# One exponential on three engines for layer 2's probabilities, and new seams around the layers of a one-core transformer kernel

## The chip, the cores and the metric

The kernel runs on one core of a Trainium2 chip (trn2). The metric is the device time of one execution in microseconds (us); the median of three runs before is 2788.23 us. The engines are PE (TensorE, matmuls), DVE (VectorE), ACT (ScalarE), POOL (GpSimd) and SP (SyncE, which only issues DMAs here). Each runs its own program in order and waits on semaphores for the others.

## The reference

Eight sequences of 512 tokens, width 512, 16 heads of 32, float32 throughout. Two residual layers, each followed by a layer norm:

```
x = layernorm(x + attention_lora(x))          # layer 1: q, k, v with a LoRA each, rope, causal softmax, output projection with a LoRA
h = rmsnorm(x, ln1_w);  attn = attention(h)   # layer 2: causal softmax attention
mod = 0.1 * tanh(attn @ A)                    # attn is only needed through A: 16 columns
g = rmsnorm(x, ln2_w)
gate = silu(g @ W_in.T + mod * (g @ A) @ B)
x = layernorm(x + (x + (gate * (g @ W_up.T)) @ W_down.T))
```

Since layer 2's attention is only used through a product with 16 columns, the kernel folds those into the values: layer 2's values have 16 columns a head, layer 1's 32.

## The kernel before

All matrix products run in a reduced float32 type (fp32r) whose inputs are split into a high part and the rest (hi and lo), so that a product is three passes: hi·hi, hi·lo, lo·hi. The kernel is one program in this order: layer 1's attention over the eight batches, a seam, layer 2's attention over the eight batches (this part also applies layer 1's output projection and layer norm to the batch that comes next), and the MLP in two sweeps of 2048 hidden columns.

Each attention layer loops over batches `b`, four groups `g` of four heads, and twelve slots (`UNITS`). A slot handles a unit `k`: one head and one third of its causal score matrix, 512 or 384 columns wide (`KEY_MAJOR`, `WIDTH`). The order of the work is written out by hand, per engine and slot; there is no scheduler. In a slot of layer 2:

- PE computes the transposed scores of unit s (`score_t_unit`, lines 264 to 276), the product of the probabilities of unit s−2 with the values (`pv_unit`, lines 296 to 313; hi and lo part alternate, the last pass after a piece of other work), scores of the next group for the row maximum (`score_unit`, line 190), and projections for the next group or batch (lines 2034 to 2084).
- ACT takes two exponentials of the unit from PSUM (`exp_unit`): line 284 writes the probabilities rounded to fp32r into SBUF (the hi part), line 285 the full ones back into the PSUM bank.
- DVE subtracts the one from the other (`lo_unit`, line 292) into the lo part. It also takes row maxima (line 204) and turns them into the shift of the softmax (lines 215, 217), splits projections (line 1866), and in group 1's slots 9 to 11 and group 2 does the layer norm of the next batch (lines 1815 to 1860).
- POOL, in layer 2, adds the two halves of each finished group (`merge`, line 1547), multiplies by the inverse of the softmax sums and adds up the groups (`weigh`, lines 1553 to 1568), and does some subtractions of splits (`attn_chunk`, line 1572, `adapter`, lines 1577 and 1579) and half of the rows of the rms norm (line 1584).

The transposed scores sit in two PSUM banks. `score_t_unit` of unit s waits until `lo_unit` of unit s−2 has read the bank (`lo_done`). The probabilities sit in a ring of three in layer 2.

SP's queue carries the loads and the moves between partitions: the stacks of q and k that the scores are computed from, the gather of a finished group (lines 584 to 586), which waits for the copies out of PSUM (`pv_copy`, line 321), and in layer 1's last batch the weights of layer 2. In layer 1's prologue SP sends the LoRA rows (`send_b`, `send_low`, lines 549 and 555). Each layer is a `Block` of its own: at its end all engines meet before the next block's programs begin. Layer 2's begins with `project_out(0)` (lines 2034 and 2039): layer 1's output projection for batch 0.

## Time and profile before

| | |
|---|---|
| runs | 2783.12, 2788.23, 2791.11 us (median 2788.23) |
| profiled execution | 2783.5 us, of which the span in the profile is 2781.7 us |
| mean granted clock of PE | 0.979 of full speed |
| layer 1's attention | 0 to about 787 us |
| the seam | about 787 to 853 us |
| layer 2's attention | about 853 to 1670 us, with batches of about 104 us |
| MLP | to the end, PE busy throughout |

In the profile, a line such as L292 is a line of the kernel before; PE is the matmul pipeline and PEld its weight loads; names with a_ and b_ belong to layers 1 and 2. "Idle before" counts the time that an engine stood still ahead of an instruction, and the name behind the arrow is what ended it. The granted clock is given as a share of 2.4 GHz.

### The profile page before, as it was taken

Reading aid. Unit: us, or ns where it says so; the run is one execution under the profiler, and the core shown is the slowest. Engines: PE = TensorE matmul, PEld = TensorE weight load, DVE = VectorE, ACT = ScalarE, POOL = GpSimd, SP = SyncE. Lnnn points to the kernel's source line nnn. Section 1 sums busy time; section 2 is a strip of 40 time slices with the busy share of each in tenths; the row PEclk is TensorE's granted clock in tenths of the full one; section 3 lists DMA queues with packets and bytes.
Section 4 is the critical chain, followed back from the end, with each engine's and each line's share of the span. In section 5 each row is a group of like instructions: output and inputs, shape, how many; then the busy total and the mean of one; then the engine's idle time right before and its main releaser. Section 6 shows DMA issues by size and latency. Waiting matters only on the chain.

```text
span 2781.7 us, 40963 instructions
## 1 busy us (share of the span) xinstructions
PE 2626.3 (94%) x13584; PEld 2016.5 (72%) x13584; DVE 1598.4 (57%) x4345; ACT 1327.0 (48%) x2739; POOL 661.8 (24%) x531
## 2 busy tenths in 40 slices
PE   7999999999878999999999889999999999999998
PEld 5777777777556667666666647888888888888886
DVE  6777777777747778788787774222222433333333
ACT  4777777777724666666666674111111321111111
POOL 4555565566321222222222221000000000000000
PEclk9999999999879999999999979999999999999999
DMA  6566666665635664555554544111111311111100
GB/s 153 113 142 145 148 131 141 146 142 128 159 97 121 127 128 109 128 129 110 129 132 103 129 84 162 47 47 47 47 47 47 115 47 47 47 47 47 47 30 31
DMA packets 174634, 276.44 MB, mean 99 GB/s; under 512 B 29556, under 2 KB 53876, under 8 KB 173940
## 3 DMA queue, kind: packets, MB, share of 16 engines
q1 hardware_dynamic: 171508, 260.57, 39.5%
q0 software_dynamic: 2304, 12.58, 1.3%
q8 instruction: 90, 1.47, 0.2%
q10 hardware_dynamic: 640, 1.05, 0.1%
q14 instruction: 92, 0.75, 0.1%
HBM read 97.03 MB, written 42.99 MB: 50 GB/s over the span
## 4 chain that ended last, share of the span: by engine, by line
PE 54%; DVE 9%; issue 3%; DMA 2%; ACT 2%; SPq 1%; POOL 1%; DVEq 0%; ACTq 0%; POOLq 0%
PE b_lin_ps L2542 13%; PE b_scores_ps L2553 13%; PE b_pv_ps L2523 6%; PE b_scores_t_ps L2523 6%; PE b_lin_ps L2071 5%; PE b_pv_ps L309 2%; DVE b_prob L292 2%; DVE b_junk L204 2%; PE b_scores_t_ps L273 2%; PE b_lin_ps L2034 2%; PE b_scores_ps L190 2%; DMA b_k_stack<-b_k_split 1%; PE b_lin_ps L2548 1%; PE b_scores_ps L2018 1%; ACT b_scores_t_ps L285 1%
## 5 line engine op out<-in xcount | busy, mean ns | idle before, releaser
L292 DVE TENSOR_TENSOR a_prob<-a_scores_t_ps,a_prob 128x384 fp32r<-128x384 f32 (+1 forms) x384 | 225.4, 593 | 139.1 <-ACT a_scores_t_ps L285 137.6
L284 ACT ACTIVATE b_prob<-b_scores_t_ps 128x384 fp32r<-128x384 f32 (+1 forms) x384 | 201.5, 525 | 215.2 <-PE b_scores_t_ps L275 194.8
L292 DVE TENSOR_TENSOR b_prob<-b_scores_t_ps,b_prob 128x384 fp32r<-128x384 f32 (+1 forms) x384 | 226.1, 593 | 102.4 <-ACT b_scores_t_ps L285 101.9
L284 ACT ACTIVATE a_prob<-a_scores_t_ps 128x384 fp32r<-128x384 f32 (+1 forms) x384 | 202.0, 526 | 154.8 <-PE a_scores_t_ps L275 129.9
L309 PE MATMUL a_pv_ps<-a_prob,a_value 128*65 128x512 f32 (+3 forms) x1024 | 273.4, 336 | 0.2 <-DVE a_prob L292 0.2
L309 PE MATMUL b_pv_ps<-b_prob,b_value 128*33 128x512 f32 (+3 forms) x1024 | 271.1, 333 | 0.2 <-DVE b_prob L292 0.2
L204 DVE CUSTOM_DVE_ANT_0 b_junk<-b_scores_ps,spare 128x512 bf16<-128x512 f32 (+3 forms) x512 | 226.8, 483 | 61.1 <-PE b_scores_ps L190 59.1
L204 DVE CUSTOM_DVE_ANT_0 a_junk<-a_scores_ps,spare 128x512 bf16<-128x512 f32 (+3 forms) x512 | 226.6, 483 | 24.8 <-PE a_scores_ps L190 22.7
L2486 DVE TENSOR_TENSOR b_res<-b_scores_ps,b_first_gate 128x512 f32<-128x512 f32 x64 | 44.2, 691 | 331.5 <-PE b_scores_ps L2553 331.5
L2486 DVE TENSOR_TENSOR stage<-b_scores_ps,b_junk 128x512 f32<-128x512 f32 x64 | 44.3, 692 | 327.9 <-PE b_scores_ps L2553 327.9
L1117 PE MATMUL a_lin_ps<-x_split,w_split 128*128 128x512 f32 x768 | 216.8, 397 | 1.3 <-DVE w_split L911 1.0
L273 PE MATMUL b_scores_t_ps<-b_q_stack,b_k_stack 114*128 114x512 f32 (+3 forms) x512 | 157.1, 348 | 52.6 <-DVE b_prob L292 49.8
L2071 PE MATMUL b_lin_ps<-b_h_split,w_split 128*128 128x512 f32 x768 | 201.3, 398 | 1.9 <-ACT b_h_split L1667 1.2
L285 ACT ACTIVATE a_scores_t_ps<-a_scores_t_ps 128x384 f32<-128x384 f32 (+1 forms) x384 | 201.5, 525 | 0.0
L285 ACT ACTIVATE b_scores_t_ps<-b_scores_t_ps 128x384 f32<-128x384 f32 (+1 forms) x384 | 200.8, 523 | 0.0
L273 PE MATMUL a_scores_t_ps<-a_q_stack,a_k_stack 114*128 114x512 f32 (+3 forms) x512 | 153.0, 340 | 35.3 <-DVE a_prob L292 32.0
L273 PEld LDWEIGHTS b_scores_t_ps<-b_q_stack,b_k_stack 114*128 114x128 f32 x512 | 93.6, 194 | 110.9 <-DVE b_prob L292 92.5
L2071 PEld LDWEIGHTS b_lin_ps<-b_h_split,w_split 128*128 128x128 f32 x768 | 141.0, 190 | 36.3 <-ACT b_h_split L1667 1.6
L1117 PEld LDWEIGHTS a_lin_ps<-x_split,w_split 128*128 128x128 f32 x768 | 139.7, 190 | 31.1 <-DVE w_split L911 2.0
L2406 ACT ACTIVATE b_junk<-b_lin_ps 128x512 f32<-128x512 f32 x64 | 38.3, 598 | 244.0 <-PE b_lin_ps L2548 244.0
L2406 ACT ACTIVATE b_first_gate<-b_lin_ps 128x512 f32<-128x512 f32 x64 | 38.3, 598 | 241.1 <-PE b_lin_ps L2548 241.1
L273 PEld LDWEIGHTS a_scores_t_ps<-a_q_stack,a_k_stack 114*128 114x128 f32 x512 | 92.5, 195 | 81.1 <-DVE a_prob L292 65.9
(315 smaller groups left out, 5897.4 us busy)
## 6 DMA issues: line engine op xcount, KB each, us to landing
a_q_stack<-a_q_split SPq DMA_DIRECT2D x192, 128.0 KB, 3.6
a_k_stack<-a_k_split SPq DMA_DIRECT2D x192, 128.0 KB, 3.6
b_q_stack<-b_q_split SPq DMA_DIRECT2D x192, 128.0 KB, 3.2
b_k_stack<-b_k_split SPq DMA_DIRECT2D x192, 128.0 KB, 3.7
spare<-h_t SPq DMA_DIRECT2D x16, 1024.0 KB, 6.2
stage<-in_x_t SPq DMA_DIRECT2D x8, 1024.0 KB, 6.4
a_sum_hi<-a_pv_raw SPq DMA_DIRECT2D x32, 256.0 KB, 3.8
spare<-a_pv_raw SPq DMA_DIRECT2D x32, 256.0 KB, 4.0
```

What stands on the lines that cost most here:

```text
L204: last = dve.tensor_tensor_reduce(at.junk[:, k % 2, col:col + width], at.scores_ps[:, k % 2, col:col + width], rowmask[:, SEQ - width:SEQ] ...
L273: pe.matmul(at.scores_t_ps[:, k % 2, col:col + width], key[0:STACK_ROWS, h, kt * P:kt * P + P], q[0:STACK_ROWS, h, kt * P:SEQ], start=(i = ...
L284: act.activation(at.prob_hi[:, k % at.ring, 0:w], at.scores_t_ps[:, k % 2, 0:w], ACT.Exp, scale=SCALE)
L285: act.activation(at.scores_t_ps[:, k % 2, 0:w], at.scores_t_ps[:, k % 2, 0:w], ACT.Exp, scale=SCALE).then_inc(at.exp_done, 1)
L292: dve.tensor_tensor(at.prob_lo[:, k % at.ring, 0:w], at.scores_t_ps[:, k % 2, 0:w], at.prob_hi[:, k % at.ring, 0:w], ALU.subtract).then_in ...
L309: mm = pe.matmul(at.pv_ps[0:at.vcols, h % 2, kt * P:SEQ], at.value[:, kt, g * GH + h, :], prob[:, k % at.ring, col:col + width], start=(kt ...
L1117: mm = pe.matmul(lin_ps[:, bank, :], w_split[i][:, w, c, g * P:g * P + P], x_split[:, a, c, :], start=(x == 0), stop=False)
L2071: mm = pe.matmul(lin_ps[:, i, :], qk_split[i][:, w, c, g * P:g * P + P], h_split[:, a, c, :], start=(x == 0), stop=(x == 3 * KC - 1))
L2486: dve.tensor_tensor(self.product[bank], self.up_ps[:, bank, :], self.gate[bank], ALU.mult).then_inc(self.product_done, 1)
L2523: mm = pe.matmul(self.down_ps[t], self.product_split[kt % 2][:, a, t * P:t * P + P], self.w_down[kt][:, w, :], start=(kt == 0 and i == 0), ...
L2542: pe.matmul(self.gate_ps[:, bank, :], self.w_in_up[ft][:, w, c * 2 * P:c * 2 * P + P], self.h_split[run.pair][:, a, c, :], start=(c == 0 a ...
L2553: mm = pe.matmul(self.up_ps[:, bank, :], self.w_in_up[ft][:, w, c * 2 * P + P:(c + 1) * 2 * P], self.h_split[run.pair][:, a, c, :], start= ...
```

## The change

Part one, layer 2's probabilities. ACT takes one exponential (`exp_once`) from PSUM into a float32 tile in SBUF (two tiles that alternate, `first_gate` and a row of `spare`). DVE copies it to fp32r (`hi_unit`), POOL subtracts (`rest_unit`). Transposed scores wait for the exponential of two units before, not for the subtraction; the value products take the hi passes first and wait for the rest only before the first lo pass. POOL's program in layer 2 is now slot by slot: twelve rests a group, the merge in slot 5 and the weighing in slot 9 (group 0) or 10. `attn_chunk` and two of the four rms-norm rows (`h_rows`) go from POOL to DVE.

Part two, layer 1's prologue. ACT issues the DMAs of the LoRA rows instead of SP, the third weight's hi part comes after the first two projections, and its lo part is made on POOL.

Part three, the seams. In layer 1's last batch, SP issues the loads of `wo2` and `low_a` and `send_out_b` a group later, behind the gather. The residual of batch 0 is loaded at the end of layer 1 into a tile that both layers share, and PE computes the main passes of the first two tiles of `project_out(0)` (24 matmuls) at the end of layer 1.

```diff
@@ score_t_unit
-    at_least(pe, at.lo_done, n * UNITS + k - 1)
+    at_least(pe, at.exp_done if at.hi_done else at.lo_done, n * UNITS + k - 1)
...
+def exp_once(act, at, b, g, k):
+    u, w = number(b, g) * UNITS + k, WIDTH[k % 3]
+    act.wait_ge(at.score_t_ready, u + 1)
+    at_least(act, at.pv_done, u + 1 - at.ring)
+    at_least(act, at.lo_done, u - 1)
...
+    act.activation(exponentials(at, b, g, k)[:, 0:w], at.scores_t_ps[:, k % 2, 0:w], ACT.Exp,
+                   scale=SCALE).then_inc(at.exp_done, 1)
+
+def hi_unit(dve, at, b, g, k):
+    u, w = number(b, g) * UNITS + k, WIDTH[k % 3]
+    dve.wait_ge(at.exp_done, u + 1)
+    dve.tensor_copy(at.prob_hi[:, k % at.ring, 0:w], exponentials(at, b, g, k)[:, 0:w]).then_inc(at.hi_done, 1)
+
+def rest_unit(pool, at, b, g, k):
+    u, w = number(b, g) * UNITS + k, WIDTH[k % 3]
+    pool.wait_ge(at.hi_done, u + 1)
+    pool.tensor_tensor(at.prob_lo[:, k % at.ring, 0:w], exponentials(at, b, g, k)[:, 0:w],
+                       at.prob_hi[:, k % at.ring, 0:w], ALU.subtract).then_inc(at.lo_done, 1)
@@ pv_unit
-    pv = PV_PASSES[j]
+    pv = sorted(PV_PASSES[j], key=lambda p: p[3]) if at.hi_done else PV_PASSES[j]
     for kt, col, width, part in pv[passes]:
         if (kt, col, width, part) == pv[0]:
-            pe.wait_ge(at.lo_done, n * UNITS + k + 1)
+            pe.wait_ge(at.hi_done if at.hi_done else at.lo_done, n * UNITS + k + 1)
...
+        if at.hi_done and (kt, col, width, part) == next(p for p in pv if p[3] == 1):
+            pe.wait_ge(at.lo_done, n * UNITS + k + 1)
@@ layer 1, SP, last batch
+                if last and g == 3:
+                    send_out_b()
+                    for c in range(KC):
+                        sp.dma_start(rope_stage[c], wo2[:, c, :]).then_inc(out_in, 16)
+                    sp.dma_start(a_full[:, :, :], low_a).then_inc(out_in, 16)
...
                 if last and g == 2:
                     sp.wait_ge(w_ready, 3 * KC + 3 * KC)
                     sp.dma_start(x_stage[:, :, :], attn_hbm[:, :, 0:SEQ]).then_inc(w_in[0], 16)
-                    send_out_b()
-                    for c in range(KC):
-                        sp.dma_start(rope_stage[c], wo2[:, c, :]).then_inc(out_in, 16)
-                    sp.dma_start(a_full[:, :, :], low_a).then_inc(out_in, 16)
@@ layer 1, SP, end
             send_out_low()
+            sp.wait_ge(merged, BATCH * GROUPS)
+            sp.dma_start(both.res[:, :, :], x[0:SEQ, :].rearrange("(t p) d -> p t d", p=P)).then_inc(w_in[2], 16)
             store(BATCH - 1, GROUPS - 1)
+            sp.wait_ge(w_in[2], 80)
+            sp.wait_ge(low_made, BATCH + 3)
@@ layer 1, POOL, prologue
+            pool.wait_ge(w_ready, 2 * KC)
+            for c in range(KC):
+                pool.wait_ge(w_hi, 2 * KC + c + 1)
+                pool.tensor_tensor(w_split[2][:, 1, c, :], w_stage[2][c], w_split[2][:, 0, c, :],
+                                   ALU.subtract).then_inc(w_ready, 1)
@@ layer 1, PE, end
             low_out()
             output_times_a()
+            pe.wait_ge(low_ready, BATCH + 1)
+            for bank in range(2):
+                for y in range(3 * KC):
+                    c, (w, a) = y // 3, PASSES[y % 3]
+                    mm = pe.matmul(lin_ps[:, bank, :], x_split[:, a, c, bank * P:bank * P + P], w_split[0][:, w, c, :],
+                                   start=(y == 0), stop=False)
+                mm.then_inc(low_made, 1)
@@ layer 2, POOL
+            def step(b, g):
...
+                for slot in range(UNITS):
+                    if slot > 0:
+                        rest_unit(pool, at, b, g, slot - 1)
+                    elif not first:
+                        rest_unit(pool, at, *group(b, g, -1), UNITS - 1)
+                    if slot == 5 and not first:
+                        merge(*group(b, g, -1))
...
+                    if slot == 7 and g == 3 and has(b, 2):
                         adapter(b + 2)
-                    if not (isinstance(b, int) and b == 0 and g == 0):
+                    if slot == (9 if g == 0 else 10) and not first:
                         weigh(*group(b, g, -1))
@@ layer 2, DVE
+                    if g == 3 and 4 <= slot < 4 + KC and has(b, 2):
+                        attn_chunk(b + 2, slot - 4)
...
                     if g == 2 and not last:
+                        if slot == 0:
+                            h_rows(b + 1, 2)
+                            h_rows(b + 1, 3)
@@ layer 2, PE, project_out
+                    if y < 3 * KC and b == 0 and t < 2:
+                        continue
```

POOL's order in layer 2, around the weighing of a batch's last group. Before (`late` holds the gathered sums: 1547 merges, 1553 to 1568 weigh):

```order
L1547 TENSOR_TENSOR b_late<-b_late 64x512 [waits b_gathered]
L1553 TENSOR_TENSOR b_late<-b_late 64x512 [waits b_inverse_in,b_merged]
L1560 TENSOR_TENSOR b_late<-b_late 64x512 [waits b_added,b_normalised]
L1566 CAST b_low_split<-b_late 64x512 [waits b_low_stacked,b_z_out,b_mod_made,b_added]
L1568 TENSOR_TENSOR b_low_split<-b_late,b_low_split 64x512 [waits b_out_hi]
```

Nothing of the running group's probabilities stands between these rows. Now (327 is the rest of a unit, 1614 the merge, 1620 to 1635 the weighing):

```order
L1614 TENSOR_TENSOR b_late<-b_late 64x512 [waits b_gathered]
L327 TENSOR_TENSOR b_prob<-spare,b_prob 128x384 [waits b_hi_done]
L327 TENSOR_TENSOR b_prob<-b_first_gate,b_prob 128x512 [waits b_hi_done]
L327 TENSOR_TENSOR b_prob<-spare,b_prob 128x384 [waits b_hi_done]
L327 TENSOR_TENSOR b_prob<-b_first_gate,b_prob 128x384 [waits b_hi_done]
L1620 TENSOR_TENSOR b_late<-b_late 64x512 [waits b_inverse_in,b_merged]
L1627 TENSOR_TENSOR b_late<-b_late 64x512 [waits b_added,b_normalised]
L1633 CAST b_low_split<-b_late 64x512 [waits b_low_stacked,b_added]
L1635 TENSOR_TENSOR b_low_split<-b_late,b_low_split 64x512 [waits b_out_hi]
L327 TENSOR_TENSOR b_prob<-spare,b_prob 128x512 [waits b_hi_done]
L327 TENSOR_TENSOR b_prob<-b_first_gate,b_prob 128x384 [waits b_hi_done]
```

The merge and the weighing stand between rests of units of the running group; the rests of units 9 and 10 (the last two rows) come after the four instructions of the weighing.

ACT's order in layer 1's prologue. Before (766 makes the hi parts of weights, 809 copies projections out of PSUM):

```order
L803 ACTIVATE a_low_split<-a_lin_ps 48x512 [waits a_low_made]
L766 ACTIVATE w_split<-a_rope_in 128x512 [waits a_wk_in]
L766 ACTIVATE w_split<-a_rope_turned 128x512
L766 ACTIVATE w_split<-a_rope_out 128x512
L766 ACTIVATE w_split<-a_sum_hi 128x512
L766 ACTIVATE w_split<-spare 128x512 [waits a_wv_in]
L766 ACTIVATE w_split<-a_inverse_all 128x512
L766 ACTIVATE w_split<-spare 128x512 x2
L809 ACTIVATE a_rope_in<-a_lin_ps 128x512 [waits a_lin_ready0]
L809 ACTIVATE a_rope_in<-a_lin_ps 128x512 [waits a_lin_ready1]
```

All of the third weight comes ahead of the copies, and no DMA is among these rows. Now, with the same names (819 is the former 766, 862 the former 809):

```order
L856 ACTIVATE a_low_split<-lin_ps 48x512 [waits a_low_made]
L819 ACTIVATE w_split<-a_rope_in 128x512 [waits a_wk_in]
L819 ACTIVATE w_split<-a_rope_turned 128x512
L819 ACTIVATE w_split<-res 128x512
L819 ACTIVATE w_split<-a_sum_hi 128x512
L924 DMA low_rows<-a_low_split 16x3x512 [waits a_low_ready]
L924 DMA low_rows<-a_low_split 16x3x512 x2
L862 ACTIVATE a_rope_in<-lin_ps 128x512 [waits a_lin_ready0]
L862 ACTIVATE a_rope_in<-lin_ps 128x512 [waits a_lin_ready1]
L819 ACTIVATE w_split<-spare 128x512 [waits a_wv_in]
```

The DMAs of the low rows are issued by ACT, and the third weight stands behind the two copies of projections.

## Rows read from the trace of the kernel before

**Rows 1.** The page, part 1: busy us (share of the span) and instructions of each engine.

```profile
PE 2626.3 (94%) x13584; PEld 2016.5 (72%) x13584; DVE 1598.4 (57%) x4345; ACT 1327.0 (48%) x2739; POOL 661.8 (24%) x531
```

**Rows 2.** Windows: busy us (count) of each engine; granted PE clock, DMA share, GB/s.

```profile
787.00:800.00 13.00, 6.15 (x15) 4.85 (x16) 1.58 (x7) 0.90 (x4) 7.79 (x6) 0.50 0.55 176
957.00:1578.00 621.00, 578.43 (x3335) 421.00 (x3335) 494.81 (x1439) 402.87 (x864) 157.32 (x126) 1.00 0.56 120
1578.00:1670.00 92.00, 75.74 (x363) 46.19 (x363) 67.84 (x177) 64.19 (x140) 21.83 (x21) 0.83 0.47 99
```

**Rows 3.** PE's waits, 957 to 1578 us, then 1195 to 1240: us in total, times, longest.

```profile
PE b_scores_t_ps L273 <- DVE b_prob L292: 32.5, 58, 1.4
...
PE b_scores_t_ps L273 <- DVE b_prob L292: 3.7, 6, 1.4
```

**Rows 4.** Groups by line, 880 to 1650 us: busy, mean ns, idle before.

```profile
L292 DVE TENSOR_TENSOR b_prob<-b_scores_t_ps,b_prob 128x384 fp32r<-128x384 f32 x356 | 209.3, 592 | 90.7 <-ACT b_scores_t_ps L285 90.4
L284 ACT ACTIVATE b_prob<-b_scores_t_ps 128x384 fp32r<-128x384 f32 x356 | 186.8, 525 | 205.3 <-PE b_scores_t_ps L275 186.1 <-PE b_pv_ps L309 18.4
...
L1557 POOL COPY b_late<-b_late 64x512 f32<-64x512 f32 x8 | 5.0, 623 | 0.5
```

**Rows 5.** Single lines, whole run: ns min/median/max, first and last start.

```profile
L717 POOL TENSOR_TENSOR a_q_split<-a_rope_out,a_q_split x31: 1271/1292/1737, 46.7 to 720.8; 128x512 fp32r<-128x512 f32 x31
...
L903 DVE CAST eye<-a_rope_out x1: 219/219/219, 19.5 to 19.5; 128x128 fp32r<-128x128 f32 x1
...
L215 DVE TENSOR_SCALAR b_shift<-b_rowmax x32: 174/343/1311, 844.2 to 1646.1; 128x16 fp32r<-128x16 f32 x32
...
L928 DVE TENSOR_TENSOR x_split<-stage,x_split x18: 685/1297/1500, 7.7 to 621.3; 128x512 fp32r<-128x512 f32 x18
```

**Rows 6.** Timeline, batch 4, end of group 0: start us, us, engine, line.

```profile
1284.74 1.29 POOL L1553 TENSOR_TENSOR b_late<-b_late 64x512 f32<-64x512 f32 x1 [4.46 <-DMA b_late<-softmax_sums]
...
1287.06 0.54 DVE L292 TENSOR_TENSOR b_prob<-b_scores_t_ps,b_prob 128x384 fp32r<-128x384 f32 x1
...
1288.15 1.28 POOL L1568 TENSOR_TENSOR b_low_split<-b_late,b_low_split 64x512 fp32r<-64x512 f32 x1
...
1290.26 0.70 PE L309 MATMUL b_pv_ps<-b_prob,b_value 128*33 128x512 f32 x2
```

**Rows 7.** Timeline, batch 3, ends of groups 2 and 3.

```profile
1240.23 0.69 DVE L292 TENSOR_TENSOR b_prob<-b_scores_t_ps,b_prob 128x512 fp32r<-128x512 f32 x1 [1.32 <-ACT b_scores_t_ps L285]
...
1243.50 0.54 PE L309 MATMUL b_pv_ps<-b_prob,b_value 128*33 128x384 f32 x2
...
1265.74 0.69 DVE L292 TENSOR_TENSOR b_prob<-b_scores_t_ps,b_prob 128x512 fp32r<-128x512 f32 x1 [4.02 <-ACT b_scores_t_ps L285]
...
1268.70 0.54 PE L309 MATMUL b_pv_ps<-b_prob,b_value 128*33 128x384 f32 x2
```

**Rows 8.** Timeline, batch 3, end of group 1.

```profile
1214.96 0.45 PE L273 MATMUL b_scores_t_ps<-b_q_stack,b_k_stack 114*128 114x256 f32 x2 [0.70 <-DVE b_prob L292]
...
1217.64 1.30 DVE L1850 TENSOR_SCALAR stage<-b_res,b_mean_var,b_inv_root 128x512 f32<-128x512 f32 x2
...
1219.46 0.44 PE L273 MATMUL b_scores_t_ps<-b_q_stack,b_k_stack 114*128 114x384 f32 x1 [1.41 <-DVE b_prob L292]
```

**Rows 9.** Timeline, POOL's multiply beside a DVE instruction of 16 columns.

```profile
921.65 1.27 POOL L1553 TENSOR_TENSOR b_late<-b_late 64x512 f32<-64x512 f32 x1 [6.97 <-DMA b_late<-softmax_sums]
921.76 1.20 DVE L215 TENSOR_SCALAR b_shift<-b_rowmax 128x16 fp32r<-128x16 f32 x1
```

**Rows 10.** Timeline of PE: prologue, end of layer 1, start of layer 2.

```profile
26.46 1.22 PE L1124 MATMUL a_lin_ps<-low_rows 128*128 128x512 f32 x2 [3.78 <-DMA low_rows<-a_low_split]
...
771.15 0.69 PE L273 MATMUL a_scores_t_ps<-a_q_stack,a_k_stack 114*128 114x384 f32 x1 [4.56 <-DVE a_prob L292]
...
793.85 5.46 PE L2034 MATMUL b_lin_ps<-w_split,x_split 128*128 128x512 f32 x12 [6.88 <-PEq L430]
...
799.54 3.07 PE L2034 MATMUL b_lin_ps<-w_split,x_split 128*128 128x512 f32 x12
```

More of the change, by code:

```diff
@@ L1038, in _ @@
             constants()
-            weights(2)
             for i in range(2):
@@ L1593, in _ @@
             pool.memset(at.value[:, :, :, 2 * RANK:2 * RANK + 1].bitcast(F32), 1.0).then_inc(at.ones_set, 1)
-            pool.wait_ge(vw_made, 2)
-            for t in range(2, TT):
-                normalise_tile(0, t)
-            for c in range(KC):
-                attn_chunk(1, c)
-            adapter(1)
-            def body(b):
-                for g in range(GROUPS):
-                    if g == 2 and has(b, 1):
-                        for t in range(2, TT):
-                            normalise_tile(b + 1, t)
-                    if is_last(b) and g == 0:
+            adapter(1)
+            def step(b, g):
+                last = is_last(b)
+                first = isinstance(b, int) and b == 0 and g == 0
+                for slot in range(UNITS):
[5 more added lines that the diff above has]
+                        merge(*group(b, g, -1))
+                    if slot == 7 and last and g == 0:
                         pool.wait_ge(x1_out, BATCH * 16)
@@ L1611, in body @@
                             mlp.load_weights(pool, k)
-                    if is_last(b) and g == 2:
+                    if slot == 3 and last and g == 2:
                         for pair in range(2):
                             pool.wait_ge(at.stacked[pair], BATCH * GROUPS * 96)
+                        pool.wait_ge(at.lo_done, (BATCH * GROUPS - 2) * UNITS + 3)
                         mlp.clear(pool)
-                    if not (isinstance(b, int) and b == 0 and g == 0):
-                        merge(*group(b, g, -1))
-                    if g == 3 and has(b, 2):
-                        for c in range(KC):
-                            attn_chunk(b + 2, c)
+                        pool.wait_ge(rows_zeroed, zeroed_before + 4)
+                    if slot == 7 and g == 3 and has(b, 2):
                         adapter(b + 2)
-                    if not (isinstance(b, int) and b == 0 and g == 0):
+                    if slot == (9 if g == 0 else 10) and not first:
                         weigh(*group(b, g, -1))
+            def body(b):
+                for g in range(GROUPS):
+                    step(b, g)
             batches(pool, body, 2)
+            rest_unit(pool, at, BATCH - 1, GROUPS - 1, UNITS - 1)
             for k in range(2, 4):
@@ L1966, in _ @@
             dve.wait_ge(vw_made, 2)
-            for t in range(2):
+            for t in range(TT):
                 h_rows(0, t)
@@ L1986, in _ @@
             projected(0, 1, 1)
+            for c in range(KC):
+                attn_chunk(1, c)
             low(1)
```

94 lines of the change are left out of this document (56 added, 38 removed).

## The prediction, made before the changed kernel had run

> **What bounds the kernel now.** I began with the page: PE is busy for 94% of the span and POOL, the least used engine, for 24% [rows 1]. The profiled execution took 2783.5 us, 4.7 under the median of the three runs (2788.23); the sum below is made against it, and 4.7 is added at the end. About 0.3%, some 8.4 us, is what a measurement of this kernel can tell from no change.
>
> Then the windows. From 957 to 1578 us lie six batches of layer 2, 103.5 us each [rows 2]. PE is busy for 578.43 of the 621 us at a granted clock of 1.00, so at most 42.6 us, 7.1 a batch, can come out of this stretch by removing PE's waits, unless PE gets less work, and the change gives it the same matmuls there. The wait list of the same stretch names nearly all of it: 32.5 us before the transposed scores of line 273, for the subtraction of line 292 [rows 3]. That is 5.4 a batch. 3.7 of it lie between 1195 and 1240 us, the end of group 1 and the start of group 2 of batch 3. The wait is not DVE's duration alone: a unit passes two exponentials (525 ns each) and a subtraction (592) [rows 4] before its PSUM bank is free.
>
> **What layer 2 gives.** The second exponential goes: 0.525 us of ACT in each of 384 units. ACT is not what PE waits for, except through that chain. The scores of unit s+2 now wait for the one exponential of unit s, so the 5.4 us may go. On DVE a subtraction of 592 ns becomes a cast. No cast of 128x512 between these types stands in the trace: the nearest is 128x128 in 0.219 us, the upper bound the subtraction it replaces; I take 0.42 for 512 columns and 0.35 for 384. The new subtraction on POOL takes 1.29 us for 128x512 by the nearest row [rows 5]; for 384 columns between 0.97 (in proportion) and 1.29. I take 1.01, a little over the proportion, as if some of the time were fixed: on average 1.10 a unit, 13.2 a group.
>
> **What layer 2 takes.** Those twelve subtractions stand in POOL's program in order with the merge and the weighing, and PE's second pass of each unit's values waits for them. Before, nothing that PE needed soon stood behind a weighing. So I place POOL's chain at the times of the old schedule, group by group.
>
> *Group 0.* The weighing has four instructions; from 1284.74 to the end of the last (1288.15 + 1.28) it takes 4.69 us. DVE reaches unit 8's subtraction at 1287.06 [rows 6]; a cast there, some 0.3 earlier since two shorter ones precede, ends at 1287.1. Unit 8's rest ends at 1288.1, the weighing at 1292.8, unit 9's rest (1.29) at 1294.1. PE started that unit's second pass about 0.3 after 1290.26. Stall: **3.6 us**.
>
> *Groups 2 and 3.* Here two instructions (2.65 with the gap, as the first two of group 0) stand between the rests of units 9 and 10. The old subtraction of unit 9 starts at 1240.23; one exponential less, its cast starts 0.59 earlier. Adding 0.42, 1.29, 2.65 and 1.01 gives 1245.0, against a second pass about 0.2 after 1243.50 [rows 7]: **1.3 us**. The same sum from 1265.74 gives 1270.5 against 1268.9: **1.6 us**.
>
> *Group 1 into 2.* DVE is saturated by the layer norm's short instructions, and two rows of it (h_rows, 1.30 for two) come over from POOL. Below: the waits of 0.70 and 1.41 us [rows 8] go, −2.1. Above: POOL's chain there (rest, multiply, copy, rest: 1.29 + 1.29 + 0.62 + 1.01, the copy by [rows 4]) stands wholly in DVE's way, 4.2, and the two rows add 1.3: +5.5. I take the middle, **+1.7**.
>
> Why POOL should hold up DVE at all: a 128x16 instruction of DVE that takes 174 ns at its least [rows 5] took 1.20 us when it started 0.11 us after a POOL multiply (921.65 + 1.27) [rows 9], that is, until that one had ended; DVE's subtraction with both inputs in SBUF takes 0.685 at least and 1.297 in the median of layer 1, where POOL works beside it [rows 5]. The casts of the change read SBUF and write SBUF beside POOL's subtractions. No row shows a cast next to a POOL instruction, so the forecast charges this only in group 1. The Trainium skill (SBUF — State Buffer, "Who interferes with whom") states that VectorE and GpSimd share a port pair as an exclusive lock for whole instructions, that casts in two-port modes take it, and so do instructions with two SBUF inputs; this speaks against the change, and the two rows agree for a scalar operation and for two SBUF inputs. By it the sum would be the third rival's instead of mine.
>
> Other edits: the four subtractions of attn_chunk move to DVE (0.685 each alone) in group 3's slots 4 to 7; DVE sat idle 4.02 us before 1265.74 [rows 7], which hides them; without that cover they cost 2.7. The merge moves behind the rest of unit 4; its data comes around slot 5 in the old order too, so nothing; if the gather is late, unit 5's rest is late with it.
>
> Sum per batch: 3.6 + 1.7 + 1.3 + 1.6 = 8.2, minus the waits that lie elsewhere (5.4 − 3.7 = 1.7): **+6.5**, for batches 0 to 6 **+45**. The last batch (92 us [rows 2]) has a group without projections where cast and rest may run in series: between 0 and 12 (a rest each for twelve units); I take **+4**.
>
> **The seams.** *Prologue:* PE waited 3.78 us at 26.46 for the rows that SP sent [rows 10]; ACT now sends them earlier, but POOL's four subtractions (4 × 1.29) run beside the rope on DVE. Between −3.8 and +1: **−1.5**. *End of layer 1:* a wait of 4.56 us at 771.15; the gather that came before it was queued behind loads on SP, which now follow it [rows 10]. Between −4.6 and 0: **−4**. *Between the layers:* PE idles 6.88 us before 793.85, then runs twelve matmuls in 5.46 and twelve in 3.07 us [rows 10]. These 8.5 us now start at about 787.7 and end at 796.2, or at 798.6 if all run at the first dozen's pace (the stretch's granted clock is 0.5, 1.2 GHz [rows 2]), 2.4 to 4.8 after the old start: between −6.1 and −3.7: **−4.5**. The second layer's other engines start those 2.4 to 4.8 us later, with PE busy meanwhile. Together −10.
>
> **Total** 45 + 4 − 10 = +39: 2783.5 + 39 + 4.7 = **2828 us**.
>
> **Rivals.**
> *POOL's line is hidden.* ACT has 25 us a batch less (48 × 0.525); after a stall nothing is late behind it, and a stall may only take the place of one that would have come. Then 5.4 × 7 = 38 and the seams' 10 go: 2740, or 2760 if half of the waits stay. It decides at the weighing: if a rest of 384 columns takes 0.7 us or less, or the weighing's input comes late enough that POOL does it in its idle time, units 9 and 10 meet PE. For it: PE's idle time is 32.5 us of precisely the chain that is shortened. Against: POOL has 13.2 + 4.7 + 1.3 = 19.2 us in a group of some 26 (103.5 / 4), in line. Chance 0.30.
> *POOL delays but doesn't block DVE.* The group 1 term falls to −2.1, so 2.7 a batch, +19 + 4 − 10 = +13: 2801. If the seams give all of their bounds (14.5) and the groups 2 or more, it is within 0.3%. Chance 0.12, a third of it within.
> *DVE is blocked everywhere.* Group 1 costs 5.5 (+3.8) and group 0 some 0.8 more, since unit 8's cast waits for a POOL instruction: 4.6 × 7 = +32, so 2860. Chance 0.10.
> *The clock falls.* A stretch with waits shows 0.83 [rows 2], batch 7's; the middle batches show 1.00. Stalls of 3.6 us could bring that into them: 15 to 40 us more, an estimate from 0.83 over a few us per batch: 2843 to 2868. Chance 0.08.
> *Gains and stalls cancel.* 2780 to 2796. Chance 0.08.
> The forecast itself: 0.32, with its own range of 2800 to 2860.
>
> **How the numbers follow.** Slower: 0.32 + 0.08 + 0.10 + 0.08 = 0.58; same: 0.04 + 0.08 = 0.12; faster 0.30. The range reaches from 2745 (inside the hidden case, below which the full gain lies) to 2885 (the blocked case with the last batch's upper bound): 0.85 or so, less what no case holds. Since both signs hold much, the likeliest case's own range stands above.
>
> **What would show it.** Right: in the middle batches the wait list leads with PE's values (the second pass) waiting for POOL's rest, 5 to 9 us a batch, at the end of group 0 above all; batches of about 110 us; DVE's casts with a median near 0.4 and a tail to 1.3 us. Wrong: batches of 98 to 100 us, waits for POOL under 2 us a batch, or rests of 384 columns well under 1 us. For the seams: no 4.56 us wait near 771, and PE busy between 788 and 796.

## The result, and the profile after

The changed kernel takes 2890.27 us (median of 4 runs, 2886.19 to 2892.40) against 2786.74 for the kernel before, run beside it: a ratio of 1.0371, 95% interval 1.0358 to 1.0384, so 103.5 us slower. I had forecast 2828, with a range that ended at 2885, and gave slower a chance of 0.58. The direction was right and so was the first place; the size was not.

The page of the kernel after, parts 1 and 5 (columns as in the rows above; line 346 is the former 309, line 276 the former 273, 327 is POOL's new subtraction):

```profile
span 2890.6 us, 40962 instructions
...
PE 2666.2 (92%) x13584; PEld 2041.0 (71%) x13584; DVE 1617.2 (56%) x4385; ACT 1177.1 (41%) x2355; POOL 1046.3 (36%) x875
...
L346 PE MATMUL b_pv_ps<-b_prob,b_value 128*33 128x512 f32 (+3 forms) x1024 | 304.7, 348 | 124.2 <-POOL b_prob L327 103.8
...
L327 POOL TENSOR_TENSOR b_prob<-spare,b_prob 128x384 fp32r<-128x384 f32 x186 | 211.0, 1135 | 203.1 <-DVE b_prob L321 203.0
...
L276 PE MATMUL b_scores_t_ps<-b_q_stack,b_k_stack 114*128 114x512 f32 (+3 forms) x512 | 150.2, 335 | 1.4 <-ACT b_junk L314 1.2
```

POOL went from 24% to 36% [rows 1]. The wait before the transposed scores, 32.5 us of the kernel before in six batches alone [rows 3], is 1.4 us now in all eight: that part of the change does what it says. In its place PE waits 124.2 us before the value products, 103.8 of them for POOL.

The two profiled executions, 2892.4 and 2783.5 us, are 108.9 us apart. 104 of these lie in layer 2; the other 4.9 lie just behind it (a last wait of 2.66 us for POOL at 1777 us, then twelve matmuls in 4.60 us that took 2.93 before). Windows over layer 2, first of the kernel before, then of the one after, the latter with its six middle batches and with two stretches that I come back to:

```profile
853.00:1669.00 816.00, 749.86 (x4250) 537.40 (x4248) 641.91 (x1851) 532.60 (x1141) 199.92 (x162) 0.98 0.55 118
```

```profile
853.00:1773.00 920.00, 785.41 (x4249) 559.26 (x4247) 656.34 (x1889) 383.52 (x758) 581.85 (x503) 0.94 0.49 105
964.00:1669.00 705.00, 608.51 (x3338) 439.13 (x3335) 505.23 (x1473) 290.72 (x575) 441.09 (x383) 0.95 0.50 106
989.00:1025.00 36.00, 33.08 (x156) 23.05 (x156) 22.47 (x70) 11.51 (x22) 18.33 (x17) 0.86 0.36 69
1109.00:1141.00 32.00, 29.03 (x156) 20.74 (x156) 22.43 (x70) 11.51 (x22) 18.40 (x17) 1.00 0.39 77
```

Layer 2 begins at 853 us in both. It lasts 816 us before and 920 after. PE's idle time rises from 66.1 (816 − 749.86) to 134.6 us (920 − 785.41), so **68.5 us are waits**. PE's busy time rises by 35.6 us for the same matmuls, with the mean granted clock at 0.94 instead of 0.98: **35.6 us are the clock**. For the six middle batches: idle 96.5 us, 16.1 a batch, where it was 7.1 [rows 2]; busy 608.51 instead of 578.43, 5.0 a batch. Together 14.0 a batch, and (705 − 621) / 6 is 14.0. Of the remaining 20 the first batch has 7 and the last 13.

That the busy time is the clock's is seen in the last two rows: the same 156 matmuls of a group 1, of batch 1 and of batch 2, take 33.08 us where the stretch was granted 0.86 and 29.03 at 1.00. The lower level is 0.5, 1.2 GHz; the middle batches of the kernel before never fell to it [rows 2].

PE's waits in the six middle batches (us in total, times, longest):

```profile
PE b_pv_ps L346 <- POOL b_prob L327: 70.6, 74, 3.1
PE b_pv_ps L346 <- DVE b_prob L321: 14.0, 11, 1.8
PE b_scores_ps L2092 <- POOL b_b_split L1641: 3.8, 5, 0.8
PE lin_ps L2160 <- DVE b_q_split L1933: 3.7, 5, 0.7
```

And the timeline at the end of group 0 of batch 2, the place that the forecast put first:

```profile
1104.16 1.02 POOL L327 TENSOR_TENSOR b_prob<-b_first_gate,b_prob 128x384 fp32r<-128x384 f32 x1 [0.29 <-DVE b_prob L321]
...
1105.13 1.28 POOL L1620 TENSOR_TENSOR b_late<-b_late 64x512 f32<-64x512 f32 x1
...
1106.10 0.60 DVE L321 CAST b_prob<-spare 128x512 fp32r<-128x512 f32 x1 [2.02 <-ACT spare L314]
...
1106.50 1.35 POOL L1627 TENSOR_TENSOR b_late<-b_late 64x512 f32<-64x512 f32 x1
...
1107.91 0.60 POOL L1633 CAST b_low_split<-b_late 64x512 fp32r<-64x512 f32 x1
...
1108.59 1.25 POOL L1635 TENSOR_TENSOR b_low_split<-b_late,b_low_split 64x512 fp32r<-64x512 f32 x1
...
1109.81 1.26 POOL L327 TENSOR_TENSOR b_prob<-spare,b_prob 128x512 fp32r<-128x512 f32 x1
...
1111.12 0.42 PE L346 MATMUL b_pv_ps<-b_prob,b_value 128*33 128x512 f32 x1 [3.12 <-POOL b_prob L327]
...
1111.18 0.49 ACT L314 ACTIVATE spare<-b_scores_t_ps 128x384 f32<-128x384 f32 x1 [3.99 <-POOL b_prob L327]
```

The cast of unit 9 is done at 1106.7. Its rest could start then; POOL has begun the weighing at 1105.13, right behind the rest of unit 8, and reaches it at 1109.81. PE waits 3.12 us. The last row is a link that I had not counted: the exponential of unit 11 waits 3.99 us for the same rest, because there are only two tiles for the exponentials. So a late rest also delays ACT. What that link costs is seen further down, in `spread_hi_act`: little.

### The profile page after: what moved, and what is told of

The parts are those of the page before. It is cut to its first block, busy times and chain, and to the rows that moved or that the text cites. A ratio compares the mean times of both kernels' runs of the same rounds, so it can differ in the third digit from the quotient of the medians.

```text
span 2890.6 us, 40962 instructions
## 1 busy us (share of the span) xinstructions
PE 2666.2 (92%) x13584; PEld 2041.0 (71%) x13584; DVE 1617.2 (56%) x4385; ACT 1177.1 (41%) x2355; POOL 1046.3 (36%) x875
## 3 DMA queue, kind: packets, MB, share of 16 engines
q8 instruction: 90, 1.47, 0.2%
## 4 chain that ended last, share of the span: by engine, by line
PE 52%; DVE 7%; POOL 6%; issue 4%; ACT 1%; DMA 1%; SPq 0%; DVEq 0%; POOLq 0%; ACTq 0%
PE lin_ps L2618 12%; PE b_scores_ps L2629 12%; PE b_pv_ps L2599 6%; PE b_scores_t_ps L2599 6%; PE lin_ps L2147 5%; POOL b_prob L327 4%; PE b_pv_ps L346 3%; PE lin_ps L2110 2%; PE b_scores_ps L193 2%; DVE b_prob L321 2%; DVE b_junk L207 1%; PE b_scores_t_ps L276 1%; POOL b_late L1620 1%; POOL b_late L1627 1%; PE lin_ps L2624 1%
## 5 line engine op out<-in xcount | busy, mean ns | idle before, releaser
L346 PE MATMUL b_pv_ps<-b_prob,b_value 128*33 128x512 f32 (+3 forms) x1024 | 304.7, 348 | 124.2 <-POOL b_prob L327 103.8
L327 POOL TENSOR_TENSOR b_prob<-spare,b_prob 128x384 fp32r<-128x384 f32 x186 | 211.0, 1135 | 203.1 <-DVE b_prob L321 203.0
L327 POOL TENSOR_TENSOR b_prob<-b_first_gate,b_prob 128x384 fp32r<-128x384 f32 (+1 forms) x192 | 216.6, 1128 | 135.7 <-DVE b_prob L321 135.7
L346 PEld LDWEIGHTS b_pv_ps<-b_prob,b_value 128*33 128x33 f32 x1024 | 108.6, 120 | 171.7 <-POOL b_prob L327 144.4
L2562 DVE TENSOR_TENSOR res<-b_scores_ps,b_first_gate 128x512 f32<-128x512 f32 x64 | 44.2, 691 | 331.1 <-PE b_scores_ps L2629 331.1
L1178 PE MATMUL lin_ps<-x_split,w_split 128*128 128x512 f32 x768 | 216.4, 396 | 1.7 <-DVE w_split L973 1.1
L2147 PE MATMUL lin_ps<-b_h_split,w_split 128*128 128x512 f32 x768 | 203.7, 402 | 2.0 <-ACT b_h_split L1727 1.2
L314 ACT ACTIVATE spare<-b_scores_t_ps 128x384 f32<-128x384 f32 x186 | 97.9, 526 | 238.3 <-POOL b_prob L327 129.0
L314 ACT ACTIVATE b_first_gate<-b_scores_t_ps 128x384 f32<-128x384 f32 (+1 forms) x192 | 101.4, 528 | 212.5 <-PE b_scores_t_ps L278 124.9
L2147 PEld LDWEIGHTS lin_ps<-b_h_split,w_split 128*128 128x128 f32 x768 | 143.6, 193 | 35.4 <-ACT b_h_split L1727 1.6
L1178 PEld LDWEIGHTS lin_ps<-x_split,w_split 128*128 128x128 f32 x768 | 139.5, 190 | 31.0 <-DVE w_split L973 2.2
```

Source lines behind the costliest of these rows:

```text
L327: pool.tensor_tensor(at.prob_lo[:, k % at.ring, 0:w], exponentials(at, b, g, k)[:, 0:w], at.prob_hi[:, k % at.ring, 0:w], ALU.subtract).th ...
L346: mm = pe.matmul(at.pv_ps[0:at.vcols, h % 2, kt * P:SEQ], at.value[:, kt, g * GH + h, :], prob[:, k % at.ring, col:col + width], start=(kt ...
L1178: mm = pe.matmul(lin_ps[:, bank, :], w_split[i][:, w, c, g * P:g * P + P], x_split[:, a, c, :], start=(x == 0), stop=False)
L2147: mm = pe.matmul(lin_ps[:, i, :], qk_split[i][:, w, c, g * P:g * P + P], h_split[:, a, c, :], start=(x == 0), stop=(x == 3 * KC - 1))
```

## The experiments

Ten kernels were run, in three sessions with the kernel before beside them (its medians: 2788.15, 2788.59 and 2787.72 us).

**The seams alone, and without the prologue.** `seams_only` undoes everything on layer 2's probabilities; `seams_no_prologue` also undoes the prologue.

```diff
@@ seams_only: layer 2 as before
-                    exp_once(act, at, b, g, slot)
+                    exp_unit(act, at, b, g, slot)
-                        hi_unit(dve, at, b, g, slot - 1)
+                        lo_unit(dve, at, b, g, slot - 1)
@@ seams_no_prologue, besides
             low(0)
-            weights(1)
-            act.wait_ge(low_ready, 1)
...
+            for n in range(1, 3):
+                weights(n)
```

> The change without its part on layer 2's probabilities (prologue, end of layer 1 and seam between the layers as changed; layer 2 as before). Theory A (the loss is POOL's line of subtractions and weighings, which PE's value products wait for, with the clock that falls in such waits): all of the loss is gone, and the time is that of before within 0.3% (2780 to 2795), since the traces show layer 2 starting 0.7 us earlier only. Rival C (a good part comes from the seams, through what they leave for layer 2): 2800 us or more.

> As the run before, with the prologue of before. The traces show layer 1's first transposed scores 4.3 us later and its third group 6.4 us later with the changed prologue. If the prologue costs that, this is 4 to 7 us faster than the kernel with all seams (2774 to 2784). If it was only made up by other waits, the same.

Measured: 2789.09 us, ratio 0.9997 (0.9987 to 1.0006); and 2784.03, ratio 0.9989 (0.9979 to 0.9998). The seams cost and gain nothing in sum, and the prologue takes away what the rest of the seams gives, some 4 to 5 us (3.9 between the means, 5.1 between the medians; the two intervals overlap). The traces agree: layer 1's first transposed scores start at 61.05 us in `seams_only` and at 56.0 in `seams_no_prologue`. What stands in the way is seen in the timeline of the kernel after:

```profile
26.32 0.73 PE L1185 MATMUL lin_ps<-low_rows 128*128 128x512 f32 x2 [3.96 <-DMA low_rows<-a_low_split]
...
28.61 1.49 POOL L795 TENSOR_TENSOR w_split<-spare,w_split 128x512 fp32r<-128x512 f32 x1 [17.45 <-ACT w_split L819]
...
28.87 1.77 DVE L1036 TENSOR_TENSOR a_rope_turned<-a_rope_turned,res 128x512 f32<-128x512 f32 x1
30.06 1.74 POOL L795 TENSOR_TENSOR w_split<-a_inverse_all,w_split 128x512 fp32r<-128x512 f32 x1
30.68 1.67 DVE L1039 TENSOR_TENSOR res<-res,a_rope_turned 128x512 f32<-128x512 f32 x1
```

DVE's products and sums of the rope, 0.68 and 0.69 us before, take 1.77 and 1.67 beside POOL's four subtractions of weights, and those take 1.5 to 1.7 rather than 1.29. The wait for the LoRA rows is still there (3.96 us against 3.78 [rows 10]) although ACT issued their DMAs itself: it issued the low row at 16.76 us, where SP had done so at 17.03, so hardly earlier.

At the end of layer 1 the 4.56 us wait near 771 us [rows 10] is gone; the longest one there is 1.63 us in `seams_no_prologue`. Between the layers the gain is in the trace too. In `seams_no_prologue` (timeline of PE) the two dozen matmuls run before the second layer starts, as I had worked out:

```profile
784.78 7.83 PE L1233 MATMUL lin_ps<-w_split,x_split 128*128 128x512 f32 x24 [0.18 <-DVE a_low_split L963]
794.44 0.70 PE L2064 MATMUL lin_ps<-low_rows 128*128 128x512 f32 x2 [1.83 <-PEq L432]
795.70 4.60 PE L2059 MATMUL lin_ps<-w_split,x_split 128*128 128x512 f32 x12 [0.55 <-DVE res L1838]
```

**Who issues the rows.** `rows_by_act` is `seams_no_prologue` with one half of the prologue: ACT issues the DMAs, the weights are split as before.

```diff
... (the rows of b are sent by ACT too)
-            for n in range(1, 3):
-                weights(n)
+            weights(1)
+            act.wait_ge(low_ready, 1)
+            for r, part in enumerate((0, 0, 1)):
+                act.dma_start(low_stack[RANK * r:RANK * (r + 1), :, :].bitcast(F32),
+                              low_split[:, part, :].bitcast(F32)).then_inc(low_stacked, 16)
+            weights(2)
```

> The seams without the prologue, but with ACT issuing the DMAs of the LoRA rows; the third weight is split on DVE and ahead of the projections as before. If the prologue's loss is POOL's four subtractions beside DVE's rope (DVE's subtractions and products of 0.69 us took up to 1.78 there), the first transposed scores of layer 1 start at 56.8 us as before (plus or minus 1), 2780 to 2788 us; if it is ACT's issuing, at 60 us or later and 2787 to 2792.

Measured: 2786.81 us, ratio 0.9998 (0.9989 to 1.0007); layer 1's first transposed scores at 57.6 us. They start at 56.0 in `seams_no_prologue` and at 61.05 in `seams_only`; layer 2's first start at 849.9, 848.1 and 855.4. The first expectation is met. The times can't tell the two halves of the prologue apart (0.9989, 0.9998 and 0.9997, intervals that overlap); by the traces, one of each kernel, POOL's subtractions beside the rope are the larger part of the loss. Whether ACT's issuing costs 1 us or nothing stays open.

**Layer 2 alone.** The complement of `seams_only`.

```diff
@@ the kernel before, with exp_once, hi_unit, rest_unit, POOL's new order and the moves to DVE
-                    exp_unit(act, at, b, g, slot)
+                    exp_once(act, at, b, g, slot)
```

> The kernel before with layer 2's probabilities as changed and no other edit. Theory A: the whole loss, 2885 to 2895 us. Rival C: 2840 to 2870.

Measured: 2891.13 us, ratio 1.0366 (1.0350 to 1.0382). All of the loss is here; rival C falls.

**The weighing cut up.** Each instruction of the weighing goes behind another rest.

```diff
-                    if slot == (9 if g == 0 else 10) and not first:
-                        weigh(*group(b, g, -1))
+                    start = 8 if g == 0 else 9
+                    if slot >= start and not first:
+                        weigh(*group(b, g, -1), (slot - start,))
```

> The change with POOL's weighing cut into its instructions, one after each of the rests of units 7 to 10 (group 0) or 8 and 9 (others), instead of all in one place. The work on every engine is the same. Theory A (PE waits for rests that stand behind a block of 2.6 to 4.7 us on POOL): the wait of 3.1 us at the end of group 0 falls under 1 us, those of 1.5 to 1.7 at the other weighings under 0.5, so 4 to 5 us a batch and some clock: 2840 to 2860 us. Rival (POOL is simply too busy, or the casts are late): no change, 2880 to 2895.

Measured: 2849.34 us, ratio 1.0221 (1.0206 to 1.0237): 41 us back with the same work on every engine. Windows and waits of its middle batches:

```profile
959.00:1640.00 681.00, 605.00 (x3388) 435.77 (x3387) 521.10 (x1497) 295.31 (x587) 452.39 (x390) 0.98 0.52 111
```

```profile
PE b_pv_ps L346 <- POOL b_prob L327: 44.4, 74, 1.5
PE b_pv_ps L346 <- DVE b_prob L321: 15.0, 17, 1.8
PE b_scores_ps L2190 <- POOL b_low_split L1632: 4.8, 6, 1.0
```

The longest wait falls from 3.1 to 1.5 us, the total for POOL from 70.6 to 44.4, and the clock rises from 0.95 to 0.98. So the block on POOL was a cause, and a late rest is paid for twice: as the wait, and in the clock. The wait at the end of group 0 fell under 1 us as expected (0.86 in batch 2); the others did not fall under 0.5: the longest, 1.5 us, lies at the end of a group 3. (The window holds 6.1 batches of 112 us each.) The new third row (0.8 us a batch) is PE's wait for the weighing's last instruction, which now comes later.

**The rounding on ACT.** ACT makes the hi part from the SBUF tile; DVE has no part in the probabilities.

```diff
+    act.wait_ge(at.exp_done, u + 1)
+    act.activation(at.prob_hi[:, k % at.ring, 0:w], exponentials(at, b, g, k)[:, 0:w],
+                   ACT.Copy).then_inc(at.hi_done, 1)
...
-    dve.wait_ge(at.exp_done, u + 1)
-    dve.tensor_copy(at.prob_hi[:, k % at.ring, 0:w], exponentials(at, b, g, k)[:, 0:w]).then_inc(at.hi_done, 1)
```

> The change with the rounding to the hi part on ACT (from the SBUF tile) rather than on DVE; POOL's subtraction and its order are untouched. Theory A: the stalls at the weighings stay (3 to 5 us at the end of groups 0, 2 and 3), only what DVE's lateness adds goes, and the time is 2840 to 2875 us. Rival B (DVE's casts and POOL's subtractions hold each other up at a shared port, and that is the loss): POOL's subtraction falls from a mean of 1.13 to about 1.0 us, PE's waits for it fall to under 3 us a batch, and the time is 2780 to 2810 us.

Measured: 2870.96 us, ratio 1.0297 (1.0282 to 1.0312): theory A. PE's waits in its middle batches (line 347 is the value product, 328 POOL's rest, 1918 h_rows and 1872 attn_chunk on DVE):

```profile
PE b_pv_ps L347 <- POOL b_prob L328: 50.8, 45, 2.5
PE lin_ps L2127 <- DVE stage L1918: 17.1, 6, 2.9
PE b_scores_ps L2093 <- DVE x_split L1872: 7.5, 5, 1.5
```

The waits for POOL go from 70.6 to 50.8 us over six batches, and those for DVE's cast (14.0) are gone. The waits at the weighings stay, though smaller than the 3 to 5 us expected: the one at the end of group 0 of batch 2 is 2.52. POOL's rests have a median of 1.01 us and a mean of 1.12, against 1.02 and 1.13 in the changed kernel: DVE's casts do not lengthen them much.

That does not take DVE out of POOL's way. DVE still has the layer norm's short instructions with both inputs in SBUF. One of them, first here and then in `moves_only` (further down: the same work on DVE, but no rests on POOL):

```profile
L1351 DVE TENSOR_TENSOR b_newton<-b_inv_root 128x8 f32<-128x8 f32 x21 | 26.2, 1247 | 0.7
```

```profile
L1282 DVE TENSOR_TENSOR b_newton<-b_inv_root 128x8 f32<-128x8 f32 x21 | 3.4, 163 | 0.5
```

1.25 us beside POOL's rests for 0.16 without them. The two other kinds with two such inputs that I looked at take 836 and 874 ns for 167 and 164; together the three cost DVE some 6 us a batch. They stand right before h_rows (line 1918), for which PE waits 17.1 us here, 2.86 of them at 1140.20; in batch 2 of `moves_only`, with the same h_rows on DVE, no such wait is in the list. So much of what now shows under DVE's name is POOL's rests again, by another way, and this run took out the casts alone, not all of the contention.

**Both.** `spread_hi_act` has the last two edits together, and no other.

> Both edits together: the weighing cut into its instructions between the rests, and the rounding on ACT rather than DVE. If the block on POOL and the late casts on DVE are two causes, their gains (41 and 19 us) add: 2825 to 2838 us, and what is left is the price of the moves to DVE (25 us alone) and of rests that still come one weighing instruction late. If they are one cause seen twice: 2843 to 2852.

Measured: 2837.21 us, ratio 1.0182 (1.0165 to 1.0198), at the upper end of the first expectation: 53 us back of the 60 that the two would give apart. Two causes, with a small overlap. Some 50 us remain. PE's longest waits in its middle batches (959 to 1640 us):

```profile
PE lin_ps L2135 <- DVE stage L1926: 19.1, 6, 3.3
PE b_pv_ps L347 <- POOL b_prob L328: 18.1, 28, 1.5
PE b_scores_ps L2101 <- DVE x_split L1880: 8.3, 5, 2.4
```

The waits for rests are down to a quarter of the 70.6 us, and the work moved to DVE leads. The two tiles for the exponentials are not in it: ACT waits 8.7 us for POOL's rests here, where the changed kernel's middle batches have 163.9.

**The moves alone.** The kernel before, with attn_chunk and the two rows of h_rows on DVE.

```diff
@@ DVE
+                    if g == 3 and 4 <= slot < 4 + KC and has(b, 2):
+                        attn_chunk(b + 2, slot - 4)
...
+                        if slot == 0:
+                            h_rows(b + 1, 2)
+                            h_rows(b + 1, 3)
@@ POOL
-                        for c in range(KC):
-                            attn_chunk(b + 2, c)
```

> The kernel before with one part of the change: attn_chunk and two rows of h_rows on DVE instead of POOL, probabilities and seams as before. My prediction charged these moves nothing for attn_chunk and 1.3 us a batch for h_rows: 2788 to 2800 us. The other view, by the trace of the changed kernel (PE waits some 4 us a batch for DVE at the end of group 1 and 2 to 3 in group 3): 2810 to 2835.

Measured: 2813.91 us, ratio 1.0090 (1.0069 to 1.0111). The second view: 25 us, 3.6 a batch over seven. PE's waits in its batch 2 (about 1067 to 1174 us; 2007 is the product that needs attn_chunk):

```profile
PE b_scores_t_ps L273 <- DVE b_prob L292: 6.4, 10, 1.6
...
PE b_scores_ps L2007 <- issue: 1.0, 1, 1.0
PE b_lin_ps L2073 <- DVE b_q_split L1848: 0.9, 1, 0.9
```

The wait before the transposed scores rises from 5.3 to 6.4 us, and two new ones of 0.9 and 1.0 us appear, both in group 3, where attn_chunk now stands (what ended the second the profile doesn't show; the product there needs attn_chunk). The idle 4.02 us on DVE [rows 7] that I named as the cover of attn_chunk lie right before the subtraction of unit 9; attn_chunk stands in slots 4 to 7. The two moves were not run apart.

**Does the wait at line 273 have to be?** Two tries at a version that beats both. `lo_from_sbuf` keeps two exponentials and DVE's subtraction, but the second exponential goes to the SBUF tile, so that the PSUM bank is free without DVE. `lo_from_sbuf_g01` does so in groups 0 and 1 alone. Both stand on `seams_no_prologue`.

```diff
-    at_least(pe, at.lo_done, n * UNITS + k - 1)
+    at_least(pe, at.exp_done if at.exp_tiles else at.lo_done, n * UNITS + k - 1)
...
-    act.activation(at.scores_t_ps[:, k % 2, 0:w], at.scores_t_ps[:, k % 2, 0:w], ACT.Exp,
+    act.activation(exponentials(at, b, g, k)[:, 0:w], at.scores_t_ps[:, k % 2, 0:w], ACT.Exp,
                    scale=SCALE).then_inc(at.exp_done, 1)
```

> The kernel with the seams but the prologue of before; layer 2 keeps two exponentials on ACT and the subtraction on DVE, and POOL its old program. New: the second exponential goes to an SBUF tile, and the transposed scores wait for it rather than for DVE's subtraction, which reads the tile. If the 5.4 us a batch before line 273 were the cost of DVE's place in that chain, and DVE's subtraction with two SBUF inputs isn't held up much by POOL (24% busy): 2740 to 2765 us. If the waits only move to the value products, or DVE is blocked by POOL: 2775 to 2795.

> The subtraction from an SBUF tile as in lo_from_sbuf, in groups 0 and 1 alone, where POOL has no rms-norm rows and no attn_chunk; groups 2 and 3 subtract from PSUM as before. By the trace of lo_from_sbuf groups 0 and 1 are 0.5 to 1 us shorter each than before and groups 2 and 3 1.5 to 4 us longer. If POOL's blocks are what makes DVE's subtraction late: 2772 to 2782 us, below both kernels. If the waits only move: 2784 to 2795.

Measured: 2807.71 us, ratio 1.0069 (1.0055 to 1.0083), slower than either expectation; and 2793.89, ratio 1.0024 (1.0013 to 1.0035), the second expectation. The timeline of `lo_from_sbuf`, batch 5, group 3, shows what a subtraction with both inputs in SBUF meets on DVE:

```profile
1370.67 5.37 POOL L1611 TENSOR_TENSOR x_split<-stage,x_split 128x512 fp32r<-128x512 f32 x4
...
1373.60 3.14 DVE L308 TENSOR_TENSOR b_prob<-spare,b_prob 128x384 fp32r<-128x384 f32 x1
...
1376.79 0.43 PE L325 MATMUL b_pv_ps<-b_prob,b_value 128*33 128x128 f32 x3 [2.48 <-DVE b_prob L308]
```

DVE's subtraction, 0.55 us alone, takes 3.14 and ends at 1376.74. POOL's four subtractions, 1.34 us each in the mean, end at 1376.04: DVE's stands through the rest of the third and all of the fourth and ends 0.70 us behind it, about its own length, as if it got its inputs only then. PE waits 2.48 us for it. In groups 0 and 1 POOL has little to do, and still nothing is gained; PE's waits over the middle batches of `lo_from_sbuf_g01`:

```profile
PE b_scores_t_ps L276 <- DVE b_prob L309: 19.7, 31, 1.7
PE b_pv_ps L326 <- DVE b_prob L309: 17.1, 17, 1.6
```

The wait before the transposed scores falls from 32.5 to 19.7 us [rows 3], and 17.1 appear before the value products, which need the same subtraction two slots later. My reading, which no run isolates: DVE's lateness sets this wait, more than the PSUM bank. (The 19.7 us are those of groups 2 and 3, where the bank is held as before; and this window is 610 us long, the other 621.)

`seams_no_prologue` has the lowest time of the ten, 0.11% under the kernel before. Its interval just leaves 1 out, but it is one of ten such comparisons and the gain is well inside the 0.3% that I had named as what a measurement can tell, so a gain over the kernel before is not established.

## Why the prediction was wrong

The mechanism was right: PE's second pass waits for POOL's rest, worst at the end of group 0, and the wait list leads with it, as the last part of the prediction said it would. "POOL's line is hidden" was the wrong rival, and the transposed scores' wait did go. The size failed: the profiled run took 108.9 us more where the sum said 39. Of the 70 us between, 35.6 are the clock in layer 2, 19.5 are waits there (68.5 for 45 + 4), 10 the seams, and 5 lie just behind layer 2. The terms one by one (the 13 of the last batch hold a part of the clock's 35.6):

1. *Stalls per batch, forecast +6.5, measured +9.0* (16.1 − 7.1). By place, in batch 2, three of the four terms held: group 0 had 3.6 and shows 3.12; group 3's weighing had 1.6 and shows 2.09; the end of group 1 had +1.7 and shows four waits of 0.85, 0.71, 1.79 and 0.78, 4.1 in all, where the kernel before had 2.4. What failed is group 2's weighing (1.3, shows 0.87 and 1.54) and the places that the sum had at nothing: the first slots of group 2 (three waits, 1.0) and group 3 before its weighing (five waits of 0.31 to 0.76, 3.2). Of the waits that this batch had elsewhere before, 4.4 went, where the sum took back 1.7. That 1.7 was too little for its own terms: of the 3.7 us of line 273's waits that it left out, the term of group 1 gives back 2.1. With that put right the terms make 4.9 a batch, further off, so the +6.5 owes some of its nearness to the slip. (The range's upper end is another: the blocked case with the last batch's bound is 2868, not 2885.) The waits at the end of group 1 (timeline of PE, kernel after; the third is for DVE's cast, behind the two rows of h_rows):

```profile
1139.03 0.42 PE L346 MATMUL b_pv_ps<-b_prob,b_value 128*33 128x512 f32 x1 [0.85 <-POOL b_prob L327]
...
1142.35 0.36 PE L346 MATMUL b_pv_ps<-b_prob,b_value 128*33 128x384 f32 x1 [0.71 <-POOL b_prob L327]
...
1144.74 0.53 PE L346 MATMUL b_pv_ps<-b_prob,b_value 128*33 128x128 f32 x2 [1.79 <-DVE b_prob L321]
1146.05 0.31 PE L346 MATMUL b_pv_ps<-b_prob,b_value 128*33 128x128 f32 x1 [0.78 <-POOL b_prob L327]
```

2. *attn_chunk, forecast 0, measured 2.7 in group 3 of batch 2 of `moves_only`* (new waits of 0.89, 0.76 and 1.01 us): just what the prediction gave for it "without that cover". The step that failed is "DVE sat idle 4.02 us, which hides them": the idle time lies behind attn_chunk's slots. h_rows and attn_chunk together cost 25 us by themselves, shown by `moves_only`, where the forecast had charged 1.3 a batch for the one and nothing for the other.

3. *The clock, forecast 0 in the main case, measured 35.6 us.* I had it as a rival at 0.08, with 15 to 40 us. It should have been a term of the sum: the forecast itself had stalls of 3.6 us in batches where no wait above 1.9 had been, and the parts of layer 2 with more waits showed a low clock [rows 2]. That the clock follows the waits is seen over the same window of layer 2 in other runs, with the same 4250 matmuls (`hi_on_act`, `weigh_spread`, `spread_hi_act`):

```profile
852.00:1752.00 900.00, 778.50 (x4250) 559.99 (x4248) 512.35 (x1506) 581.04 (x1140) 560.11 (x503) 0.93 0.49 107
```

```profile
851.00:1729.00 878.00, 768.61 (x4250) 545.71 (x4248) 668.34 (x1889) 382.54 (x758) 584.60 (x503) 0.96 0.51 110
```

```profile
852.00:1717.00 865.00, 767.18 (x4250) 552.54 (x4248) 531.86 (x1506) 579.45 (x1141) 558.60 (x503) 0.95 0.52 112
```

Against the kernel before, PE's idle time is up by 68.5 us in the changed kernel and by 55.4, 43.3 and 31.7 in these; its busy time is up by 35.6, 28.6, 18.8 and 17.3, about half in each (0.43 to 0.55). That this holds run by run is shown; why it is half is not. A single wait doesn't settle it: the 3.13 us wait in batch 1 was followed by a fall, the 3.12 us one in batch 2 was not (the two stretches above).

4. *The seams, forecast −10, measured 0.* The prologue, forecast −1.5, costs some 4 to 5 us (`seams_only` against `seams_no_prologue`); "ACT now sends them earlier" was 0.3 us. I had seen that POOL's subtractions run beside the rope and had priced that at 1 us at most, though the row for DVE's subtraction in company, 1.297 against 0.685 [rows 5], was on the table: four to six instructions of DVE at 0.61 us more each are 2.4 to 3.7 us. Of the other two, −8.5 together in the forecast, 4.1 arrived by the medians and 5.7 by the start of layer 2's transposed scores (848.1 us for 853.8).

5. *The last batch, forecast +4, measured 13 up to 1773 us*, and 18 with the wait and the slow matmuls just behind. The longest wait for a rest in the whole run, 5.1 us, is there. The sum had taken a value in the lower half of its 0 to 12.

Of the shared port: the forecast charged it in group 1 alone, and by the Trainium skill's rule (SBUF — State Buffer, "Who interferes with whom") it would have been 2860. The rule agrees with the prologue, with the 3.14 us subtraction and with casts of up to 1.47 us against 0.28 at the least. How much of the loss it makes stays open: `hi_on_act` gives 19 of 104 us back by taking the casts out, POOL's order alone is worth 41, but in `hi_on_act` DVE's short instructions still met POOL's rests, as shown above. The casts themselves came out as forecast, with medians of 0.405 and 0.420 us and a tail (the last part had said near 0.4, to 1.3); the batches did not, at 118 us instead of 110.

What stays open: how the remaining 50 us of `spread_hi_act` divide. The two moves cost 25 by themselves; how much of the rest is POOL's rests in the way of DVE's short instructions, and how much is rests that still come late, no run shows. The two tiles for the exponentials are little of it by the trace.

## What to carry to other kernels

Work that is taken off a busy engine and put on an idle one joins that engine's line: list what it will stand behind there, in instructions and microseconds, and compare that with the time until it is needed. Long work on the same engine that nobody waits for is then best cut up and put between the pieces. Where an edit brings waits of some microseconds into a stretch in which the matmul engine had none, count the clock as a term of its own; here it added about half of the added waits once more.
